# Attention scores of a Flamingo-style layer: 32-row fp32 products plus one bf16 matmul, in place of stacked bf16 parts placed by DMA

### What is the reference?

```python
q = heads(concat([ssm_states, hidden_states]) @ Wq, 32)      # D = 8, 4 query heads share a key head
k, ssm_k = heads(hidden_states @ Wk, 8), heads(ssm_states @ Wsk, 8)
mask = concat([(delta >= 0) & (delta < 64), (delta >= 0) & (delta < 32)])   # delta = query - key
scores = where(mask, q @ kcat.T / sqrt(8) + slopes * (-delta), -inf)
o = softmax(scores) @ vcat
x = x + tanh(g_xattn) * (o @ Wo)
# feed-forward: top 8 of 128 in each half of 4 heads, top 8 of their 64 sums, then
hidden = silu(x2 . e_down[i]) * relu(score);  out = hidden . e_up[i];  x = x + tanh(g_ffn) * out
```

### Which lines change?

- Queries are projected densely, 128 output rows at a time, for each batch and each half of the heads. They are then spread over the four query heads of a group by multiplying with a mask, so that the 32 rows of a key head hold one query head of 8 rows each and zeros elsewhere. Keys are projected from a copy of the weights in which each head's columns stand four times (`wk_spread`), so that they land on the same 32 rows.
- Scores are fp32 products of these 32 rows, two key heads alternating on different rows of TensorE. Bias and mask come from one bf16 matmul per head (for the transposed scores together with the negated maxima, in 43 rows).
- The negated maxima are rounded into two bf16 parts on VectorE, transposed by a bf16 matmul with an identity, and copied by ScalarE to rows of `query_rows`.
- The splitting into parts, all DMAs that place operands inside the chip's memory, the separate far scores and their exponentials are gone; loads are reordered, `ctx` and `wkv` are now issued by ScalarE.
- The order of calls on TensorE is another one, as the end of the diff shows.

```diff
-FAR_AT = {3: KB * (NBLK + 1), 2: KB * (NBLK + 1) + QB}
-KALL = KB * (NBLK + 1) + len(FAR_AT) * QB
...
+KALL = KB * NBLK
+def near_at(n):
+    return KB * (n - 1), KB * (n + 1)
+def far_at(n):
+    return KB * (n - 2) + QB, KB * (n - 1)
...
-        shared = sb("shared", [128, nq + nk], BF16)
-        other = sb("other", [128, nq + nk], BF16)
-        q_op = [s[0:rows, 0:nq].rearrange("r (h n t) -> r h n t", h=NKV, n=NBLK) for s, rows in zip((shared, other), ROWS)]
-        k_op = [s[0:rows, nq:nq + nk].rearrange("r (h t) -> r h t", h=NKV) for s, rows in zip((shared, other), ROWS)]
+        q_op = per_batch(sb, "q_op", [128, NC, NBLK, NJ, QB])
+        k_op = per_batch(sb, "k_op", [128, NC, KALL])
...
-        def place_q(engine, b, products, row, which, loaded):
...
-                engine.dma_start(q_op[b][row + D * i:row + D * i + D].rearrange("d h n t -> d h (n t)"),
-                                 q_parts[64 * b:64 * b + 64, part, :]).then_inc(loaded, 16)
...
+        def wk_spread(copy, a):
+            heads = wkv_sb[:, a, :, 0:NKV * D].rearrange("p k (h d) -> p k h d", d=D)
+            for k in range(KC):
+                last = copy(wk_sb[:, a, k], heads[:, k].unsqueeze(2).broadcast_to([128, NKV, NJ, D]))
+            last.then_inc(wk_ready, 1)
...
-                place_k(sp, b, LEAD, 0, (0, 1, 2), k_lead_loaded[b])
-                place_k(sp, b, REST, R_REST, (0, 1, 2), k_rest_loaded[b])
...
+                load(max_rows[64 * odd:64 * odd + ROWS, :, :], c_max[odd, :, :, :], max_rows_loaded)
+            load(bident[:, :], c_bident[:, :], bident_loaded)
+            load(near_rows[:, :, :], c_near[:, :, :], near_rows_loaded)
+            load(query_rows[:, :, :], c_queries.unsqueeze(1).broadcast_to([ROWS, B * NC, NBLK * NJ * QB]), query_rows_loaded)
...
-                place_q(pool, b, REST, R_REST, (2, 1, 0), q_rest_loaded[b])
...
-                    pool.dma_start(q_op[1][R_MAX + part:R_MAX + part + 1, heads].rearrange("r h n t -> r (h n) t"),
-                                   mt_parts[1][:, half, part, :]).then_inc(max_loaded[half], 16)
...
+            def k_copy(b):
+                act.wait_ge(k_projected, b + 1)
+                nc.scalar.copy(k_op[b][:, :, :], k_ps[b][:, :, :]).then_inc(k_ready, 1)
+            def q_spread(b, c):
+                act.wait_ge(q_projected, NC * (b + 1))
+                act.wait_ge(small_loaded, 16)
+                for j in range(NJ):
+                    last = nc.scalar.mul(q_op[b][:, c, :, j, :], q_ps[b][c].rearrange("p (n q) -> p n q", n=NBLK), heads_own[:, j:j + 1])
+                last.then_inc(q_ready[b], 1)
...
+            def less_copy(b, c):
+                act.wait_ge(less_filled, NC * b + c + 1)
+                if b == 0 and c == 0:
+                    act.wait_ge(query_rows_loaded, 16)
+                nc.scalar.copy(query_rows[R_LESS:R_LESS + N_LESS, NC * b + c, :], less_ps[b][c][0:N_LESS, :]).then_inc(less_ready, 1)
...
-            def q_rest_of(to, done):
...
-            def k_rest_of(to, done):
...
-            def last_part(split, parts, rest, rest_ready, first=0):
...
+            def q_spread(b, c):
+                dve.wait_ge(q_projected, NC * b + c + 1)
+                dve.wait_ge(small_loaded, 16)
+                v.tensor_tensor(q_op[b][:, c], q_ps[b][c].rearrange("p (n q) -> p n q", n=NBLK).unsqueeze(2).broadcast_to([128, NBLK, NJ, QB]),
+                                heads_own.unsqueeze(1).unsqueeze(3).broadcast_to([128, NBLK, NJ, QB]), ALU.mult).then_inc(q_ready[b], 1)
...
+            def max_round(b, c):
+                dve.wait_ge(max_taken, NPAIR * b + 2 * c + 2)
+                v.tensor_copy(m_parts[b][:, c, :, 0, :], m_neg[b][:, NG4 * c:NG4 * c + NG4, :].rearrange("p h n -> p n h")).then_inc(max_rounded, 1)
+            def max_remain(b, c):
+                dve.wait_ge(max_rounded, NC * b + c + 1)
+                v.tensor_tensor(m_parts[b][:, c, :, 1, :], m_neg[b][:, NG4 * c:NG4 * c + NG4, :].rearrange("p h n -> p n h"),
+                                m_parts[b][:, c, :, 0, :], ALU.subtract).then_inc(max_split, 1)
...
-            def project_q(a, heads):
...
+            def project_q(b, c):
+                if b == 0 and c == 0:
+                    pe.wait_ge(wq_loaded, 16)
+                if c == 0:
+                    pe.wait_ge(ctx_loaded[b], 16)
+                    pe.wait_ge(xn_t_ready, b + 1)
+                for a in range(NSRC):
                     for k in range(KC):
...
+                        last = mm(q_ps[b][c], wq_sb[:, KC * a + k, 128 * c:128 * c + 128], src[a][b][:, k, :],
+                                  start=(not (b and c) and a == 0 and k == 0), stop=(a == 1 and k == KC - 1))
+                last.then_inc(q_projected, 1)
...
+            def project_k(b, c):
+                if b == 0 and c == 0:
+                    pe.wait_ge(wk_ready, NSRC)
+                for a in range(NSRC):
+                    to = k_ps[b][:, c, :].rearrange("p (m a t) -> p a m t", a=NSRC, t=QB)[:, 1 - a]
                     for k in range(KC):
...
+                        heads = wk_sb[:, a, k, NG4 * c:NG4 * c + NG4].rearrange("p h j d -> p (h j d)")
+                        last = mm(to, heads, src[a][b][:, k, :],
+                                  start=(c == 0 and a == 0 and k == 0), stop=(a == 1 and k == KC - 1))
...
             def max_scores(b, p):
+                for h in range(2):
+                    kv, r = 2 * p + h, slice(64 * h, 64 * h + K_MAX)
+                    mm(m_ps[:, 2 * (p % 2) + h, :], max_rows[r, 0, 128 * (kv // 2):128 * (kv // 2) + 128], max_rows[r, 1, :], start=True, stop=False)
+                for n, (lo, hi) in enumerate(SEEN):
+                    for h in range(2):
+                        kv = 2 * p + h
+                        r, c = slice(32 * (kv % NG4), 32 * (kv % NG4) + 32), kv // NG4
+                        last = mm(m_ps[:, 2 * (p % 2) + h, MAX_AT[n]:MAX_AT[n + 1]], q_op[b][r, c, n].rearrange("p j q -> p (j q)"), k_op[b][r, c, lo:hi],
+                                  start=False, stop=True)
+                last.then_inc(max_filled, 1)
+            def less_rows(b, c):
                 if b == 0:
...
+                    if c == 0:
+                        pe.wait_ge(bident_loaded, 16)
+                        pe.wait_ge(k_ready, B)
+                    else:
+                        pe.wait_ge(q_ready[1], NC)
+                else:
+                    pe.wait_ge(o_raw_ready[0], c + 1)
+                pe.wait_ge(max_split, NC * b + c + 1)
+                for n in range(NBLK):
...
+                    last = mm(less_ps[b][c][0:N_LESS, 128 * n:128 * n + 128], m_parts[b][:, c, n].rearrange("p a h -> p (a h)"), bident[:, :],
+                              start=(n == 0), stop=True)
+                last.then_inc(less_filled, 1)
...
+            def pieces(n):
+                if n:
+                    return [(0, NEAR, n, near_at(n)[0], 0)]
+                return [(QB * i, QB, m, far_at(m)[0], NEAR) for i, m in enumerate(FAR)] + [(KB + QB * a, QB, 0, QB * a, KB + QB * a) for a in range(NSRC)]
+            def near_products(b, p):
+                n_before = NKV * b + 2 * p
+                if n_before == 0:
+                    pe.wait_ge(v_ready, B)
+                else:
+                    pe.wait_ge(near_exp, n_before)
+                for n in (1, 2, 3, 0):
+                    for row, keys, m, at, _ in pieces(n):
+                        for h in range(2):
+                            kv = 2 * p + h
+                            r, c = slice(32 * (kv % NG4), 32 * (kv % NG4) + 32), kv // NG4
+                            mm(s_ps[row:row + keys, h, 128 * n:128 * n + 128], k_op[b][r, c, at:at + keys], q_op[b][r, c, m].rearrange("p j q -> p (j q)"),
+                               start=(n == 1), stop=False)
+            def near_rest(b, p):
+                if b == 0 and p == 0:
+                    pe.wait_ge(near_rows_loaded, 16)
+                pe.wait_ge(less_ready, NC * b + p // 2 + 1)
...
-                    for n, at, width, after in ((0, KB, KB, 0), (1, NEAR_AT[1], NEAR, 0), (2, NEAR_AT[2], NEAR, 0), (2, FAR_AT[2], QB, NEAR),
-                                                (3, NEAR_AT[3], NEAR + QB, 0)):
-                        to = MAX_AT[n] + after
-                        last = mm(bank[:, to:to + width], q_op[b][0:R_REST, kv, n, :], k_op[b][0:R_REST, kv, at:at + width], start=True, stop=True)
...
-            def less_max(to, kv, n, keys):
...
-                return mm(to, ones[:, NBLK * (kv % NG4) + n, 0:keys], mt_parts[0][:, kv // NG4, :], start=False, stop=True)
...
-            def max_there(b, half):
...
+                    rows = query_rows[0:K_NEAR, NC * b + p // 2, :]
+                    mm(s_ps[:, h, 128:512], near_rows[0:K_NEAR, kv, 0:NEAR], rows[:, 128:512], start=False, stop=True)
+                    for row, keys, m, _, at in pieces(0):
```

(232 more changed lines are left out.)

290 lines of the change are left out of this document (97 added, 193 removed).

### Where does the old version spend its time?

The page is one execution under the profiler, slowest core; times in us unless marked ns, Lnnn a source line. Parts: engine busy times, 40 slices in busy tenths (PEclk is TensorE's granted clock), DMA queues, the critical chain, the costliest instruction groups (busy, mean ns, idle before and its releaser), DMA issues.

```text
span 109.2 us, 2696 instructions; the slowest of 8 cores (106.1 to 109.2 us)
## 1 busy us (share of the span) xinstructions
PE 87.0 (80%) x1134; PEld 71.2 (65%) x1134; DVE 65.3 (60%) x217; ACT 31.2 (29%) x67; POOL 9.8 (9%) x20
## 2 busy tenths in 40 slices
PE   7559795000698999948899989899999299999990
PEld 2158792000475867736688978799999178998870
DVE  5700064000277886633636999999999999985001
ACT  4001224560002755337686242335320200000000
POOL 7400026400000003120200000200000000000000
PEclk9999999655558999999999999999999967999999
DMA  2799985869999997300000000000000000000101
GB/s 89 207 209 259 238 208 126 124 90 210 197 304 397 373 307 237 118 19 0 6 3 0 6 0 0 0 0 0 6 3 6 0 0 0 0 0 15 39 0 48
DMA packets 6696, 10.50 MB, mean 96 GB/s; under 512 B 942, under 2 KB 5166, under 8 KB 6294
## 3 DMA queue, kind: packets, MB, share of 16 engines
q1 hardware_dynamic: 5836, 9.52, 31.8%
q10 hardware_dynamic: 432, 0.39, 2.3%
q0 software_dynamic: 416, 0.41, 2.1%
HBM read 8.66 MB, written 0.26 MB: 82 GB/s over the span
## 4 chain that ended last, share of the span: by engine, by line
PE 40%; DVE 30%; DMA 16%; issue 7%; SPq 3%; ACT 1%; POOL 1%; DVEq 0%
PE m_ps L1037 15%; PE m_ps L747 9%; DMA shared<-k_parts 8%; PE s_ps L747 5%; DMA other<-mt_parts 4%; DVE top_i L601 4%; DMA ctx_sb<-ctx_t 4%; DVE other L291 3%; DVE top_s L592 3%; PE far_ps L804 2%; DVE hs L681 2%; DVE shared L669 2%; PE m_ps L971 2%; SPq L298 2%; DVE fin_i L616 1%
## 5 line engine op out<-in xcount | busy, mean ns | idle before, releaser
L1037 PE MATMUL m_ps<-up_sb,hs 128*128 128x256 f32 x64 | 16.3, 416 | 2.4 <-DVE hs L681 2.4
L1037 PEld LDWEIGHTS m_ps<-up_sb,hs 128*128 128x128 f32 x64 | 13.0, 208 | 4.7 <-issue 2.6
L1010 PE MATMUL s_ps<-xn_t,down_sb 128*128 128x128 f32 x128 | 15.7, 277 | 0.0
L1010 PEld LDWEIGHTS s_ps<-xn_t,down_sb 128*128 128x128 f32 x128 | 14.9, 192 | 0.4 <-issue 0.2
L392 ACT ACTIVATE probs<-s_ps 128x512 f32<-128x512 f32 x16 | 9.2, 596 | 6.6 <-PE s_ps L747 6.4
L747 PE MATMUL m_ps<-shared 91*128 91x128 bf16 (+3 forms) x40 | 3.8, 259 | 8.9 <-issue 8.9
L747 PEld LDWEIGHTS m_ps<-shared 91*128 91x128 bf16 x40 | 3.4, 128 | 10.8 <-issue 10.8
L524 DVE TENSOR_REDUCE m_neg<-m_ps 128x2 f32<-128x128 f32 x8 | 2.3, 288 | 12.4 <-PE m_ps L747 12.2
L433 ACT ACTIVATE hs<-s_ps 128x512 f32<-128x512 f32 x8 | 4.8, 598 | 12.9 <-PE s_ps L1010 12.9
L804 PE MATMUL far_ps<-const-bfloat16-1.0 128*128 128x512 bf16 x18 | 7.8, 573 | 0.8 <-PEq L1200 0.8
L529 DVE TENSOR_REDUCE m_neg<-m_ps 128x4 f32<-128x640 f32 x8 | 6.5, 812 | 0.0
(11 more groups left out here) (148 smaller groups left out, 163.1 us busy)
## 6 DMA issues: line engine op xcount, KB each, us to landing
down_sb<-down_t SPq DMA_DIRECT2D x1, 2048.0 KB, 15.1
up_sb<-up SPq DMA_DIRECT2D x1, 2048.0 KB, 20.7
wq_sb<-wq SPq DMA_DIRECT2D x2, 256.0 KB, 5.2
shared<-c_qrows SPq DMA_DIRECT2D x1, 512.0 KB
other<-c_qrows SPq DMA_DIRECT2D x1, 512.0 KB
fwq_sb<-fwq SPq DMA_DIRECT2D x1, 512.0 KB, 10.8
shared<-c_krows SPq DMA_DIRECT2D x1, 384.0 KB
other<-c_krows SPq DMA_DIRECT2D x1, 384.0 KB
```

The lines of the kernel that those rows point to most:

```text
L1010: last = nc.tensor.matmul(s_ps[:, c % 2, i * T:(i + 1) * T], down_sb[:, k, a * NK:(a + 1) * NK], xn2_t[b][:, k, :], start=(k == 0), stop=( ...
L1037: last = nc.tensor.matmul(post_ps[b][:, 0:HID], hs[b][:, a, :], up_sb[:, a, :], start=(a == 0), stop=(a == NI1 - 1))
```

### How fast was the old version?

| | |
|---|---|
| time, median of 3 runs | 115.32 us (111.36 to 116.08) |
| the profiled execution | 111.04 us; span of its slowest core 109.2 us |
| TensorE matmul busy | 87.0 us (80%) |
| VectorE busy | 65.3 us (60%) |
| ScalarE busy | 31.2 us (29%) |
| GpSimd busy | 9.8 us (9%) |
| shares of the chain that ended last | PE 40%, DVE 30%, DMA 16% |
| DMA | 10.50 MB in 6696 packets |

### What happened to the run time?

Slower: a run takes 25.1% more time than it did.

| | before | after |
|---|---|---|
| time, median of 10 runs | 114.21 us (110.97 to 116.73) | 143.78 us (139.05 to 146.35) |
| ratio | | 1.251, 95% interval 1.238 to 1.264: slower |
| the profiled execution | 111.04 us, span 109.2 us | 144.50 us, span 142.7 us |
| TensorE matmul busy | 87.0 us | 128.2 us |
| VectorE busy | 65.3 us | 62.4 us |

What follows compares the result with a forecast made beforehand. Attention was to turn from waiting on DMA into a TensorE bound of about the same length: batch 0's product keys end near 59.5 us, then some 50 us unchanged. Predicted 113.0 us, range 107.0 to 119.0.

Steps and rivals of the forecast that it cites:

- A pair of heads: Batch 0's scores: about 1.07 us for a pair's maxima plus bf16 rows and about 1.75 us for its transposed scores.
- the 4.74 us: Cost of batch 1's maxima placed by DMA before the change; forecast to come back, with several TensorE gaps.
- 3 to 5 us of new waits: Attention: maxima rounded, transposed and copied before the bf16 rows, and products held until the last pair's exponentials, 3 to 5 us.
- its 59.5 us: Forecast end of batch 0's product keys, near 59.5 us where they ended near 58.6 us before.
- The max scores: Batch 0's first max scores: start near 18 to 19 us, 9 to 10 us sooner.
- The projection of queries and keys: Before the max scores: 32 dense fp32 matmuls on TensorE at 0.25 us each, 8 us.
- the value projection: In attention: 2.5 us, formerly hidden under the placing, comes onto the path.
- Two heads' products: Score matmuls: two records on different rows start in the same instant, two heads for 0.21 us per 128 columns.
- The top-k chain and the last expert matmuls: After batch 0's product keys: VectorE's chain and the expert matmuls, some 50 us, unchanged.
- a slight loss: Whole kernel: attention becomes a TensorE bound of about the same length; chance of slower 0.36.
- The named way to the other side: Attention: 32-row fp32 matmuls overlap better and stalls vanish, saving 5 us, ending near 108 us; faster by over 2% 0.32.

### Why was the prediction wrong?

The prediction was 113.0 us with a range of 107.0 to 119.0; the kernel took 143.78 us, with a ratio of 1.251 to the kernel before (1.238 to 1.264).

**Main cause.** The change takes the scores off the DMA path and turns them into fp32 products of 32 rows on TensorE, which then bounds the whole attention, and for most of it TensorE is granted only 1.2 GHz. From the first max scores to the first copy of the product keys' scores one core without the 0.81 level took 86.0 - 20.7 = 65.3 us, and 55.2 - 25.1 = 30.1 us before: 35.2 us more, of which the earlier start gave 4.4 us back. In this stretch the matmuls of the scores were busy 40.7 us, and 17.0 us before. Two experiments show the two factors. With 64 rows in each product and the same matmuls, columns and operand type, the granted clock went from 0.50 to 1.00 over most of this core's attention, the score matmuls were busy 30.9 us, and that copy came 11.7 us earlier. With operands in bf16 instead of fp32, the clock stayed at 0.50 for most of the attention, but the score matmuls were busy only 21.3 us, the copy came about 20 us earlier and the kernel took 123.9 us. With both edits together the clock stayed low and the copy came no earlier than with bf16 alone, so the two gains don't add up.

**The step that failed most: the clock.** The prediction took every duration at the full clock and doesn't mention the clock. On core 5 of the kernel before, the granted clock was 1.00 from 35 to 55 us, with bf16 products of 91 to 117 rows; it was 0.50 from 20 to 30 us, and until 25.1 us of that TensorE was idle. The kernel after shows 0.50 without idle time too, with TensorE busy 5.00 us of 5.00. A pair of heads was put at 1.07 + 1.75 = 2.82 us. It took 5.95 us in the changed kernel, 3.1 us more than forecast for each pair that met the low clock. The term was also short at the full clock: two heads' maxima took 1.51 us for 1.07 us forecast, and with 64-row products a pair took 3.22 us, and 5.66 us on a core of that same kernel at the half clock. Over eight pairs the forecast makes 22.6 us, and the score matmuls were busy 40.7 us.

**TensorE's waits were forecast to shrink and grew.** The prediction had the 4.74 us in which the chain waited for the placed maxima come back, with several gaps more, against 3 to 5 us of new waits. But these 4.74 us were not idle time of TensorE. In the trace before, the same core (core 1) shows under TensorE's waits:

```profile
PE s_ps L747 <- DMA other<-mt_parts: 1.4, 1, 1.4
```

A chain of waits names what ended last, but an engine that has other work can run through most of such a wait. When that engine becomes the bound, the wait gives back only the engine's own idle time, 1.4 us here and 0.5 us on core 5. All idle time of TensorE from the first max scores to the first copy was 30.15 - 27.70 = 2.45 us on core 1 before, so no more could come back. On core 5 it was 30.12 - 27.96 = 2.16 us before and 65.35 - 59.54 = 5.81 us after, of which 4.6 us were waits for exponentials and for the copied maxima. With the middle of each range that it states, the prediction's terms add up to 61.4 us, and to its 59.5 us only with some 2 us of gaps for which it gives no figure.

**What held.** The max scores were forecast to start at 18 to 19 us, 9 to 10 us sooner. On core 1, from which that was worked out, they started at 18.3 us, 9.9 us sooner; on the other cores they started at 18.8 to 20.7 us, 4.5 to 9.7 us sooner. Core 5 is the last of them, because the load of the key weights landed at 10.35 us and projecting began at 11.49 us, behind ScalarE's copies of them. The projection of queries and keys took 20.7 - 11.5 = 9.2 us for the 8 us forecast, and the value projection 2.2 us for 2.5. Two heads' products do run side by side. The top-k chain and the last expert matmuls did not change: from the first copy to the end core 5 took 50.2 us, and 50.9 us before. The prediction called a slight loss, but with 0.36 for slower beside 0.32 for faster that was hardly a forecast of the direction.

**The named way to the other side.** It was that 32-row products overlap better than two at a time. They can: the maxima of four heads took 1.27 us, and of two heads 1.26 us. But the time of the kernel that issued four heads in turn, 140.19 us, can't be told from the changed kernel's: near products then waited 4.9 us for exponentials (3.2 us in the changed kernel), and the clock still fell.

**Left open.** What exactly keeps the clock up isn't settled. fp32 products on 128 rows kept it but for short stretches, and on 64 rows they kept it for most of the attention, with one core at 0.50 from 30 to 40 us; fp32 products on 32 rows and bf16 products on 32 or 64 rows did not, and 32 full-width bf16 matmuls strewn in did not bring it back. What the matmuls other than the scores lost (TensorE's busy time grew by 59.54 - 27.96 = 31.6 us on core 5, 23.7 us of it in the scores) and what each of the new waits cost was read from the traces, not tried one by one.

### What carries over to other kernels?

Before moving work to TensorE in thin products, find a row of this same form in a trace and read its granted clock, as the durations of full-height matmuls don't hold for it: here a pair of heads took 5.95 us for a forecast of 2.82 us. Where an engine is about to become the bound, price the removed waits by that engine's own idle time and not by the pieces of the chain.

### What did the runs show of the hardware?

- TensorE was granted 0.50 while it was busy 5.00 us of 5.00 with 32-row fp32 products; 64-row products of the same count, columns and type ran mostly at 1.00.
- At the same clock 32 or 64 rows made little difference: a pair of heads took 5.95 us on 32 rows and 5.66 us on 64 rows at 0.50. The clock mattered: the 64-row pair took 3.22 us at 1.00.
- bf16 products ran at 0.50 on 32 rows and on 64 rows.
- Four 32-row fp32 products ran side by side: 32 records took 1.27 us, 16 records of two heads 1.26 us.
- A third level of the clock, 0.81, held on two cores of a die while the other two stayed near 1.00 (mean clocks of 0.80 and 0.82 beside 0.96 and 0.93 with 128-row products, spans of 148.7 and 146.1 us beside 135.1 and 139.2 us).
